# Preparing the first two FFN weight tiles within attention's last batches, and two FFN products ahead of the last softmax's use

## The diff under test

Names of parts, the stages of a tile and the places of calls in the loops over batches b move; no arithmetic changes. Pairs 1, 2, 3 are taken at batches 4, 6, 9 in place of 5, 8, 10. Unpacking, scaling and combining of tiles 0 and 1 stand at other places of VectorE's loop, some of them a batch earlier, with combine_w(0) in two parts. ScalarE loads scales and makes high halves a batch sooner. TensorE runs p6 of tile 0 right behind p1, ahead of the last batch's wo_prob.

```diff
@@ -330,7 +330,7 @@
             return raw[:, place_of[name] % 2].rearrange("p m r j -> p (m r j)").rearrange("p (c j) -> p c j", c=K)[:, :, 0:G]
 
 
-        NORM_AT = {2: 0, 5: 1, 8: 2, 10: 3}
+        NORM_AT = {2: 0, 4: 1, 6: 2, 9: 3}
 
         def x_parts(b):
 
@@ -472,6 +472,8 @@
                 i, duo = n % NT, n // NT * 2 * DUOS
                 if i + 2 <= END:
                     turn_w((n + 2, 0))
+                    if n == 0:
+                        keep_residual(B - 1)
                     turn_w((n + 2, 1) if i + 2 < END else duo)
                 else:
                     turn_w(duo + 1)
@@ -523,14 +525,13 @@
                         turn_x(pair, part)
                     if b == 12:
                         turn_w((0, 0))
-                    if b == 14:
+                    if b == 13:
                         turn_w((0, 1))
             keep_residual(12)
             turn_w((1, 0))
             keep_residual(13)
+            turn_w((1, 1))
             keep_residual(14)
-            turn_w((1, 1))
-            keep_residual(15)
 
             for half in range(2):
                 n0, q0 = half * NT, half * ITEMS
@@ -666,7 +667,7 @@
                 if b == 13:
                     w_low(0, "x")
                 if b == 14:
-                    for part in ("y1", "z", "y0"):
+                    for part in ("y1", "y0", "z"):
                         w_low(0, part)
             for half in range(2):
                 n0, q0 = half * NT, half * ITEMS
@@ -931,30 +932,31 @@
                 for pair, part in x_parts(b):
                     if part == "b":
                         x_high(pair, part)
+                if b == 14:
+                    w_high(0, "z")
                 copy_wop(b)
                 if b + 2 < B:
                     norm_1(b + 2)
-                if b in NORM_AT:
-                    norm_2(2 * NORM_AT[b])
-                    norm_2(2 * NORM_AT[b] + 1)
                 for at, pair in NORM_AT.items():
                     if b == at + 1:
                         x_high(pair, "a")
                     if b == at + 2:
                         x_high(pair, "c")
                         x_high(pair, "d")
-                if b == 12:
+                if b in NORM_AT:
+                    norm_2(2 * NORM_AT[b])
+                    norm_2(2 * NORM_AT[b] + 1)
+                if b == 11:
                     act.wait_ge(s_sT_out, 16 * 7)
                     load_sc((0, 0))
                     load_sc((0, 1))
-                if b == 13:
+                if b == 12:
                     w_high(0, "x")
                     load_sc((1, 0))
-                if b == 14:
+                if b == 13:
+                    load_sc((1, 1))
                     w_high(0, "y1")
-                    w_high(0, "z")
                     w_high(0, "y0")
-                    load_sc((1, 1))
 
             for half in range(2):
                 n0, q0 = half * NT, half * ITEMS
@@ -1219,10 +1221,10 @@
                 attend(b)
             scores(B - 1)
             p1(0)
+            p6(0)
             wo_prob(B - 1)
             p2(0)
             attend(B - 1)
-            p6(0)
             p7(0)
             p5(0)
             for half in range(2):
@@ -1352,16 +1354,18 @@
                                                           in1=sc[:, g % 2, part], op0=ALU.add, op1=ALU.mult)
                 last.then_inc(s_w, 1)
 
-            def combine_w(n):
+            def combine_w(n, first=True, last=True):
 
                 k = whole(n)
-                dve.wait_ge(s_w, scaled((n, 0)))
                 if is_end(n):
+                    dve.wait_ge(s_w, scaled((n, 0)))
                     for part in ("y0", "y1"):
                         dve.wait_ge(s_lo[part], n)
                     nc.vector.tensor_tensor(wf[:, 2, :], wf[:, 0, :], wf[:, 1, :], ALU.add)
                     nc.vector.tensor_scalar(wf[:, 3, :], wf[:, 0, :], -1.0, None, ALU.mult).then_inc(s_wy, 1)
-                else:
+                    return
+                if first:
+                    dve.wait_ge(s_w, scaled((n, 0)))
                     dve.wait_ge(s_w, scaled((n, 1)))
                     after(dve, s_lo["z"], k - 1)
                     nc.vector.tensor_tensor(wf[:, 4, :], wf[:, 0, :], wf[:, 2, :], ALU.subtract)
@@ -1369,6 +1373,7 @@
                     if n == NT + 1:
                         for u in (3, 4):
                             dve.wait_ge(out_done[u], 32)
+                if last:
                     dve.wait_ge(s_wy, n + 1)
                     nc.vector.tensor_tensor(wf[:, 5, :], wf[:, 2, :], wf[:, 0, :], ALU.subtract).then_inc(s_s2, 1)
                     dve.wait_ge(s_s2, k)
@@ -1522,12 +1527,14 @@
                 if not first(n):
                     add_t3(n - 1)
                     add_c22(n - 1)
-                unpack(place_of[(n + 2, 0)] if more else place_of[duo + 1])
-                if full and n != NT:
+                if n > 0:
+                    unpack(place_of[(n + 2, 0)] if more else place_of[duo + 1])
+                if full and n > 0 and n != NT:
                     scale(n + 1, 1)
                 if first(n) and n > 0:
                     add_t2(n)
-                combine_w(n + 1)
+                if n > 0:
+                    combine_w(n + 1)
                 if not first(n):
                     add_c12(n - 1)
                 if more:
@@ -1570,18 +1577,29 @@
                 maxes(b)
                 if 0 < b <= BH:
                     stats_2(b - 1)
+                if b == 12:
+                    unpack(2)
                 if b == 13:
-                    scale(0, 0)
                     scale(0, 1)
                 if b == 14:
-                    combine_w(0)
+                    combine_w(0, first=False)
                 for hf in range(2):
                     invert(b, hf)
                     copy_k(b + 1, hf)
                 if b + 2 < B:
                     stats_1(b + 2)
+                else:
+                    unpack(3)
                 for hf in range(2):
                     copy_q(b + 1, hf)
+                if b in (9, 10):
+                    unpack(b - 9)
+                if b == 12:
+                    scale(0, 0)
+                if b == 13:
+                    combine_w(0, last=False)
+                if b == 14:
+                    scale(1, 0)
                 residual(b)
                 if b == 1:
                     largest_scales()
@@ -1593,19 +1611,14 @@
                     rows_of_parts()
                 if b in (5, 6, 7):
                     powers(b - 5)
-                if b == 9:
-                    unpack(0)
-                if b == 10:
-                    unpack(1)
-                if b == 13:
-                    unpack(2)
             maxes(last)
+            scale(1, 1)
             invert(last, 0)
             invert(last, 1)
-            unpack(3)
+            combine_w(1)
+            add_t2(0)
+            unpack(4)
             residual(last)
-            scale(1, 0)
-            add_t2(0)
             for half in range(2):
                 n0, q0 = half * NT, half * ITEMS
                 for i in range(END):
```

## What the kernel has to compute

```python
# x, ctx: (16, 128, 1024) fp32
x = x + xattn(layernorm(x), ctx, ctx, Wq, bq, Wk, bk, Wv, bv, Wo, bo)
x = x + ffn(layernorm(x), w1, s1, w2, s2, w3, s3)

def xattn(x_query, x_key, x_value, ...):     # 8 heads of 128 columns, W 128 x 128
    q, k, v = proj(Wq, bq, x_query), proj(Wk, bk, x_key), proj(Wv, bv, x_value)
    scores = einsum('hbdk,hbek->hbde', qh, kh) * scale
    xh = einsum('hbde,hbek->hbdk', softmax(scores), vh)
    return proj(Wo, bo, xh)

def ffn(x, w1, s1, w2, s2, w3, s3):          # hidden 2752; 4-bit weights, a scale per 64
    a = einsum('bsd,hd->bsh', x, dequant(w1, s1))
    b = einsum('bsd,hd->bsh', x, dequant(w3, s3))
    return einsum('bsh,dh->bsd', silu(a) * b, dequant(w2, s2))
```

## Where the time went without the edit

| | us |
|---|---|
| median of 3 runs | 1466.31 |
| lowest, highest | 1463.25, 1466.93 |
| the profiled execution | 1465.42 |
| its span, first to last instruction | 1463.6 |
| TensorE busy in it | 1428.3 (98%) |
| DVE, ACT, POOL busy | 1017.2, 488.3, 716.5 |

### One profiled run, no edit

One profiled execution on the slowest core, in us unless ns is written; L12 is line 12 of the kernel. 1 busy time (PEld: TensorE's weight loads), 2 busy tenths in 40 slices (PEclk: granted clock), 3 DMA queues, 4 the chain that ended last, 5 costly groups with the idle time before them and its releaser, 6 DMA issues.

```text
span 1463.6 us, 20098 instructions
## 1 busy us (share of the span) xinstructions
PE 1428.3 (98%) x7105; PEld 724.2 (49%) x7105; DVE 1017.2 (69%) x1768; ACT 488.3 (33%) x874; POOL 716.5 (49%) x633
## 2 busy tenths in 40 slices
PE   8999898999999999999998999999999999999999
PEld 7888763444444444444443444444444444444443
DVE  5896568888888887555664588888888874334322
ACT  5777543333333333222221133333333333111110
POOL 2566645555555554266563365555555552222221
PEclk9999899999999999999999999999999999999999
DMA  7488946555445444489999864444454452655853
GB/s 208 128 202 198 235 129 128 117 116 115 116 116 116 116 120 102 91 178 199 201 220 188 182 151 115 116 116 115 115 116 116 115 123 31 151 128 108 192 119 94
DMA packets 361649, 202.74 MB, mean 139 GB/s; under 512 B 299890, under 2 KB 324174, under 8 KB 361550
## 3 DMA queue, kind: packets, MB, share of 16 engines
q1 hardware_dynamic: 334798, 133.02, 41.5%
q10 hardware_dynamic: 26752, 68.44, 18.6%
HBM read 135.34 MB, written 17.31 MB: 104 GB/s over the span
## 4 chain that ended last, share of the span: by engine, by line
PE 79%; DVE 2%; DMA 1%; POOL 1%; ACT 1%; issue 1%; SPq 1%; DVEq 0%; ACTq 0%
PE bank L1067 17%; PE bank L1068 17%; PE bank L1069 17%; PE bank L1186 9%; PE bank L1188 9%; PE bank L1187 9%; DMA turned<-nat 1%; POOL w L629 1%; PE bank L1183 1%; PE bank L1182 1%; DVE w L1390 0%; DMA sc<-s2T 0%; SPq L417 0%; POOL w L635 0%; DVE wf L1351 0%
## 5 line engine op out<-in xcount | busy, mean ns | idle before, releaser
L629 POOL TENSOR_TENSOR w<-wf,w 128x512 f16<-128x512 f32 x302 | 397.1, 1337 | 298.9 <-ACT w L823 298.9
L1067 PE MATMUL bank<-xT,w 128*128 128x512 f16 x1208 | 458.6, 380 | 5.8 <-POOL w L629 5.8
L1068 PE MATMUL bank<-xT,w 128*128 128x512 f16 x1208 | 458.6, 380 | 0.0
L1069 PE MATMUL bank<-xT,w 128*128 128x512 f16 x1208 | 458.4, 379 | 0.0
L823 ACT ACTIVATE w<-wf 128x512 f16<-128x512 f32 (+2 forms) x174 | 158.8, 936 | 453.9 <-PE bank L1069 352.4
L1186 PE MATMUL bank<-w,hbuf 128*128 128x512 f16 x672 | 255.8, 381 | 8.3 <-POOL w L635 8.3
L1390 DVE SCALAR_TENSOR_TENSOR w<-turned,offset,sc 128x256 f32<-128x256 int16 x168 | 127.7, 844 | 184.6 <-POOL w L635 183.3
L1187 PE MATMUL bank<-w,hbuf 128*128 128x512 f16 x672 | 255.7, 381 | 0.0
L1188 PE MATMUL bank<-w,hbuf 128*128 128x512 f16 x672 | 255.7, 381 | 0.0
L635 POOL TENSOR_TENSOR w<-w 128x512 f16<-128x512 f32 x88 | 102.1, 1161 | 277.5 <-ACT w L831 277.5
L1351 DVE SCALAR_TENSOR_TENSOR wf<-turned,sc 128x512 f32<-128x512 int16 x172 | 214.3, 1286 | 20.5 <-POOL w L629 10.7
(11 more groups left out here) (121 smaller groups left out, 1399.8 us busy)
## 6 DMA issues: line engine op xcount, KB each, us to landing
sc<-s2T ACTq DMA_DIRECT2D x88, 256.0 KB, 5.2
raw<-in_L_ffn_w_dram SPq DMA_DIRECT2D x84, 256.0 KB, 3.3
sc<-s1T ACTq DMA_DIRECT2D x84, 256.0 KB, 4.0
sc<-s3T ACTq DMA_DIRECT2D x84, 256.0 KB, 3.9
hbuf<-in_x_dram SPq DMA_DIRECT2D x16, 512.0 KB, 5.2
hbuf<-in_ctx_dram SPq DMA_DIRECT2D x16, 512.0 KB, 5.6
x_res<-hbuf SPq DMA_DIRECT2D x16, 512.0 KB, 5.7
raw<-in_L_ffn_w_dram SPq DMA_DIRECT2D x40, 192.0 KB, 5.4
```

What stands on the lines that cost most here:

```text
L629: last = nc.gpsimd.tensor_tensor(w[:, j, 1, :], wf_part(part)[:, j], w[:, j, 0, :], ALU.subtract)
L1067: nc.tensor.matmul(dst, w_hi, x_hi, start=start, stop=False, skip_group_check=more)
L1068: nc.tensor.matmul(dst, w_hi, x_lo, start=False, stop=False, skip_group_check=more)
L1069: return nc.tensor.matmul(dst, w_lo, x_hi, start=False, stop=stop, skip_group_check=more)
```

## A guess before measuring

TensorE was taken to bound the kernel, with all its listed waits on the path. About 24 us to be won, less 5 to 9 us lost in new short waits, left about 16 us: 1450 us, range 1442 to 1461.

## Measured

New time over old: 1.0033, so close to no change.

| | kernel before | kernel changed |
|---|---|---|
| median, 20 runs each | 1467.28 us | 1471.84 us |
| lowest, highest | 1462.69, 1474.97 | 1465.81, 1477.61 |
| span of the profiled execution | 1463.6 us | 1467.7 us |
| TensorE busy in it | 1428.3 us | 1428.6 us |

The changed kernel takes 1.0033 times the time of the kernel before (95% interval 1.0021 to 1.0046): 4.6 us slower, where 16 us faster was forecast.

What follows compares the result with a forecast made beforehand.

Steps and rivals of the forecast that it cites:

- The handover to the FFN: Last softmax and tile 1: waits of 1.9 and 5.5 us go with the slow clock, some 9 to 10 us.
- The waits of the last batches: Late attention batches: the 6.8 us gap behind VectorE's scale(0, 0) and the 3.1 us gap behind ScalarE's copies go.
- The price of the pressed x work: Batches 4 to 9, plus scale(1, 1) ahead of the last reciprocals: 5 to 9 us lost in new short waits.
- The strongest other side: Pressed x work and transposed-tile waits open 2 to 4 us gaps in four or more batches: 1472 us; slower 0.04.

## Review

### Why the prediction was wrong

**The main cause.** The change is a gain of about 12 us and a loss of 13 to 16 us under one name. The loss is the x work, of which two pairs are taken two batches after the pair ahead of them in place of three, and the last one a batch earlier: with that alone put back into the changed kernel it took 1455.7 us in place of 1471.8 (0.9938 of the kernel before in place of 1.0033), and with that alone put into the kernel before it took 1480.0 us in place of 1467.3 (there together with norm_2 behind x_high). Most of it comes from the two middle pairs: with only the last pair put back the kernel took 1467.6 us. The gain is the weight tiles made ready early and p6 drawn ahead, and nearly all of it falls at the handover to the FFN.

**What bounds the kernel.** The prediction said that TensorE sets the time and that every wait in attention and at the handover is on the path. The traces agree: TensorE is busy for 1428.3 us before and 1428.6 us in the changed kernel, so nearly all of the 4.1 us between the spans is idle time of TensorE, and none of what it lost in attention was made up behind. By stages of its own timeline the difference is -0.4 us up to batch 5's value product, +8.6 to batch 11's, +5.1 to batch 15's and -9.3 from there to the end.

**The handover to the FFN** was forecast to give back the 1.9 us wait at the last softmax, the 5.5 us wait ahead of tile 1 and the slow clock behind it, some 9 to 10 us. From batch 15's value product to the third weight tile TensorE takes 43.6 us in place of 53.8, 10.2 us less. This step was right, in mechanism and size. It was not of one size everywhere, though: in the other five kernels with the weight work at its new places that stretch took 43.6 to 47.9 us, a gain of 6 to 10 us.

**The waits of the last batches** were forecast to go: the 6.8 us one, because the scales are loaded a batch sooner and the scaling stands behind invert, and the 3.1 us one, with their slow clock, up to 14 us. This step failed, and it is the one that turned the forecast round. Both waits did go, but the time did not: batches 11 to 15, which took 58.5 us before, take 63.6 us, against 42.8 without a wait. Two others came: 6.7 us behind an unpack that waits for a tile's transposition queued behind two x transpositions, and 7.5 us behind the statistics of batch 15, whose load was queued behind four. What the prediction left out is SyncE's queue: it read the wait for scales as a matter of where one call stands, and didn't ask which transfers the earlier x work would set in front of others. Nor is the queue all of it. With the x work back at its old batches and the weight work at its new places, these batches still took 56.6 us: there VectorE stood 9.2 us in the scaling of the first weight tile until GpSimd had finished pair 3's low halves out of the same buffer. So of the up to 14 us forecast here not more than 1.9 came, even without the early pairs. Single repairs of the order in the changed kernel won little: batch 15's load ahead of the transpositions left the median at 1471.8 us, unpack(1) a batch later gave 1469.5, and both together 1464.0 us. Whether the DMA engines' own rate sets a floor there stays open: their busy share is 1.0 to 1.2 from 140 to 200 us in the changed kernel, but no run took transfers away.

**The price of the pressed x work** was put at 5 to 9 us, together with that of scale(1, 1) ahead of the last reciprocals. Batches 5 to 11 alone lost 8.6 us in the changed kernel, and 8.7 to 10.2 us in the five other kernels with pairs 1 and 2 early. The place named was right and its size at the upper end; the mechanism was named too loosely. The waits do not follow VectorE's load, busy 36.8 of 40 us, that the prediction quoted first. They follow GpSimd, which does 8.7 us of x work in one run ahead of the softmax scaling: the two batches in which this happens account for 6.4 of the 8.6 us. Another 1.7 us is the batch in which ScalarE stands 2.2 us for a buffer of the pair before. This attribution is read from the trace; no run moved those pieces alone. scale(1, 1), the scaling of the second tile's other half, cost nothing visible: VectorE ran it at 210.5 us without a wait, and TensorE, with p6 ahead, has no listed wait at the last softmax.

**The strongest other side** was put as pressed x work and waits for transposed tiles opening gaps of 2 to 4 us in four or more batches, ending at 1472 us. It had got a chance of 0.04. The measured 1471.84 us meets its number, which is in part luck: the gaps were two short ones of 2.2 us and two long ones of 6.7 and 7.5 us, outside its 2 to 4 us, and the longest was behind a load of x and not a transposed tile. The rows for a larger one were at hand: the transfer queue before shows the four transpositions of pair 3 holding it for 17 us, with the last load going out 4.5 us ahead of them. SyncE's program has that load a batch behind the place to which the change moves the transpositions, so their order was certain to turn round.

### What to carry to other kernels

When work is moved a stage earlier, list for each in-order engine, and for the queue that issues the transfers, what it now stands ahead of: here the load of the last batch fell behind 18.7 us of transpositions. A mean load tells nothing of a burst (GpSimd was busy 24.3 of 37 us between 73 and 110 us in the changed kernel, and still held TensorE up); lay the pieces of one batch end to end ahead of the one piece that the bounding engine needs (8.7 us here, in a batch of 10.7). And a change of two parts wants each part run alone, as here one was worth -11.6 us and the other +12.8.

### What the runs showed of the hardware

- A DMA transposition of x held the issuing queue far longer than a plain transfer, and not always for the same time. In the changed kernel the two of a pair's parts c and d held SyncE's queue for 3.7 us at 85.5 us and for 9.4 us at 138.0 us. The four of the last pair held it for 18.7 us there, and for 8.7 to 22.4 us over the eight kernels, while plain transfers held it for 0.3 to 0.9 us in most rows. What sets the time within this range no run isolates.
- TensorE's granted clock did not answer every gap of the same length alike. Behind waits of 2.2 us the same 16 matmuls took 3.07 us in one place of the changed kernel (they take 1.95 us at full clock, so 1.2 GHz, the lower of the two clocks, for part of them) and 2.16 us in another (2.4 GHz, nearly all of them), and with the last pair of x put back the same two places gave 3.66 and 2.95 us. The second place makes the difference between 74.6 and 76.2 us from batch 5 to 11 of these two kernels: between the value products on either side of it TensorE took 13.29 us in the one and 14.87 us in the other, with waits of the same length.
- The kernel with batch 15's load ahead ran from 1462.4 to 1477.9 us in 10 runs, where both repairs together ran from 1463.0 to 1468.1 us. Its one trace, of a short run, can't say where the long ones lost it; that stays open.
